# Cross-attention and FFN on one core: first batch by halves of its tokens, twelve early weight pieces, mask copied by ScalarE

### What is the reference?

```python
def attention(q, k, v, mask):           # q: layernorm(x), k = v = ctx
    xq = q.reshape(b, s, 8, 4, 16)
    xk = k.reshape(b, t, 8, 16); xv = v.reshape(b, t, 8, 16)
    scores = jnp.einsum('bsgrd,btgd->bgrst', xq, xk) / math.sqrt(16) + mask
    return jnp.einsum('bgrst,btgd->bsgrd', softmax(scores), xv).reshape(b, s, 512)

def ffn(x, w1, w1_scale, w3, w3_scale, w2, w2_scale):   # act_quant only divides by its scale and multiplies it back
    g = linear(x, w1, w1_scale); u = linear(x, w3, w3_scale)
    return linear(jax.nn.silu(g) * u, w2, w2_scale)

x = x + attention(layernorm(x), ctx, ctx, mask)
x = x + ffn(layernorm(x), ...)
```

### What does the change do?

Batch 0 is taken by halves of its tokens (128 tokens, all four octets) instead of by pairs of octets: maxima, shift, exponential, values and weighing of half j use only the tokens of j, and the maxima are no longer split into a high and a low part before they are turned. Part of the inverse root of batch 0's layernorms moves from GpSimd to VectorE. Twelve pieces instead of seven are prepared before step 0 or beside it; their high half is a copy by GpSimd, and eight of them stand in GpSimd's order before the roots of the second layernorm. The loads of keys, values and x are spread between the loads of weights. For six octets of batches 2 and 3 (all but the first of each), ScalarE copies the scaled mask into the score banks in place of the four matmuls of L400.

```diff
-EARLY = 7
+EARLY = 12
+MASKED = [q for q in OCTET_AT if q >= 2 * OCTS and q % OCTS]
@@ sync
-            sp.dma_start(mask_raw[:, :], mask).then_inc(in_mask, 16)
-            sp.dma_start(sel_raw[:, 0:HALVES, :], sel[:, 0:HALVES, :]).then_inc(in_sel, 16)
+            load_keys(0, range(2))
             sp.dma_start(scl[:, :, :, :], scales).then_inc(in_scl, 16)
             load_weights(0)
+            load_weights(1)
             load_values(0)
-            load_weights(1)
             load_x(1)
-            load_keys(1)
-            load_values(1)
-            load_weights(2)
-            load_x(2)
-            load_weights(3)
-            load_keys(2)
-            load_values(2)
-            load_weights(4)
-            load_x(3)
-            load_keys(3)
-            load_values(3)
-            for k in range(5, len(LOADS)):
+            for k in range(2, len(LOADS)):
                 load_weights(k)
+                if k in (5, 9):
+                    load_x((k + 3) // 4)
+                if k in (2, 6, 10):
+                    load_keys((k + 2) // 4, range(0, 2))
+                if k in (3, 7, 11):
+                    load_keys((k + 1) // 4, range(2, 4))
+                if k in (3, 8, 12):
+                    load_values((k + 1) // 4 if k == 3 else k // 4)
@@ tensor
+            half_scores(0)
+            half_shift(0)
+            half_scores(1)
+            half_shift(1)
+            for j in range(2):
+                for i in range(2):
+                    half_values(j, i)
...
+                if not masked(q):
+                    for r in range(4):
+                        if r == 3:
+                            pe.wait_ge(a_done, q)
+                        pe.matmul(s_ps[:, r, 0:S], select, mask_split[:, :], start=True, stop=False, skip_group_check=True)
                 for r in range(4):
+                    if masked(q) and r in (0, 3):
+                        pe.wait_ge(masks_in, 2 * MASKED.index(q) + 1 + (r == 3))
                     last = pe.matmul(s_ps[:, r, 0:S], keys(b, o, r), xn[32 * r:32 * r + 32, o, :], start=False, stop=False,
                                      skip_group_check=True)
@@ vector
+            def newton_of(k):
+                dve.wait_ge(ln_stat, k + 1)
+                dve.wait_ge(ln_root, k // 2 + 1)
+                link(dve.tensor_scalar(t, y, y, v, ALU.mult, ALU.mult))
+                link(dve.tensor_scalar(z, t, -0.5, 1.5, ALU.mult, ALU.add))
+                dve.tensor_scalar(rstd[:, k:k + 1], z, y, None, ALU.mult).then_inc(ln_rstd, 1)
@@ scalar
+            def masks_of(q):
+                act.wait_ge(e_done, q)
+                act.activation(s_ps[:, 0:3, 0:S], mask_sums.unsqueeze(1).broadcast_to([P, 3, S]), ACT.Copy).then_inc(masks_in, 1)
+            def last_mask_of(q):
+                act.wait_ge(a_done, q)
+                act.activation(s_ps[:, 3, 0:S], mask_sums, ACT.Copy).then_inc(masks_in, 1)
...
+            early(0, 1)
+            maximum_rows(0)
+            early(2)
+            maximum_rows(1)
+            act.activation(mask_sums, mask_raw[:, :], ACT.Copy, scale=1.0 / SCALE).then_inc(mask_scaled, 1)
+            half_exponent(0, 0)
+            half_exponent(0, 1)
+            early(3, 4)
+            half_exponent(1, 0)
+            half_exponent(1, 1)
+            early(5, 6, 7, 8, 9, 10)
             high_half(0, 0)
             high_half(0, 1)
+            early(11)
@@ gpsimd
+            def early(m):
+                k, kind = divmod(m, 3)
+                pool.wait_ge(wd_done[kind], OCTS * (k + 1))
+                pool.tensor_copy(w_hi[:, LOADS[k][1], kind, :, :], w_raw[:, kind, k % RAW, :, :]).then_inc(w_hi_done[kind], 1)
+                low(k, kind)
...
-            low(0, 0)
-            low(0, 1)
-            low(0, 2)
-            low(1, 0)
-            low(2, 0)
+            for m in range(8):
+                early(m)
             root_of(2)
             root_of(3)
-            low(1, 1)
-            low(1, 2)
-            for q in range(OCTS):
-                add_attention(q)
+            for m in range(8, EARLY):
+                early(m)
+            half_add(0)
+            half_add(1)
```

More of the change, by code:

```diff
@@ L96, with masked @@
 BACK = {back: norm for norm, (turn, back) in NORM_AT.items()}
+def masked(q):
+    return q in MASKED
 def build(nc, xq, xr, kd, vd, mask, sel, scales, w1, w3, w2, out):
@@ L187, in build @@
         ln_stat = sem("ln_stat")
+        ln_root = sem("ln_root")
         ln_rstd = sem("ln_rstd")
@@ L204, in build @@
         e_done = sem("e_done")
+        mask_scaled = sem("mask_scaled")
         v_done = sem("v_done")
@@ L223, in build, with half_exp, half_out @@
         FOURS = [s_ps, f_ps]
-        def o_bank(q):
-            return FOURS[q // 2][:, q % 2, :] if q < OCTS else s_ps[:, 3, :]
+        def half_exp(j, i):
+            return FOURS[j][:, :, i * S:(i + 1) * S], e[:, (2 * j + i) % 3, :, :]
+        def half_out(j):
+            return [s_ps[:, 2 - 2 * j + k, :] for k in range(2)]
         def t_bank(b, which, j):
@@ L234, in tokens, with key_rows @@
             return slice(b * S + j * TILE, b * S + (j + 1) * TILE)
+        def key_rows(b, r, w):
+            row = 32 * r + 16 * w
+            return kt[row:row + 16, b, :, :], kd[b].rearrange("(w r d) x (q t) -> w r d x q t", w=2, r=4, q=4)[w, r, :, :, r, :]
         block = ctx.enter_context(nc.Block())
@@ L243, in load_x, with load_keys @@
                     sp.dma_start(xs[:, :, tokens(b, j)], xr[b, :, :, j * TILE:(j + 1) * TILE]).then_inc(in_x[2 * b + j], 16)
-            def load_keys(b):
-                pairs = kd[b].rearrange("(w r d) x (q t) -> w r d x q t", w=2, r=4, q=4)
-                for r in range(4):
+            def load_keys(b, row_tiles):
+                for r in row_tiles:
                     for w in range(2):
-                        row = 32 * r + 16 * w
-                        sp.dma_start(kt[row:row + 16, b, :, :], pairs[w, r, :, :, r, :]).then_inc(in_k[b], 16)
+                        dst, src = key_rows(b, r, w)
+                        sp.dma_start(dst, src).then_inc(in_k[b], 16)
             def load_values(b):
@@ L346, in token_scores, with half_scores @@
                 last.then_inc(tok_done, 1)
[L348 to L355, removed]
-                for r in range(4):
-                    pe.matmul(banks[:, r, :].rearrange("p (i s) -> p i s", i=2), select,
-                              mask_split[:, :].unsqueeze(1).broadcast_to([P, 2, S]), start=True, stop=False, skip_group_check=True)
-                for i in range(2):
+            def half_scores(j):
+                banks = FOURS[j]
+                at = slice(j * TILE, (j + 1) * TILE)
+                pe.wait_ge(top_max, j + 1)
+                pe.transpose(banks[:, 3, 0:P], tops[:, j, :, :, :].rearrange("p r k z -> p (r k z)"), ident[:, :]).then_inc(top_turned, 1)
+                for r in range(4):
+                    if r == 3:
+                        pe.wait_ge(rows_done, j + 1)
+                    pe.matmul(banks[:, r, :].rearrange("p (o s) -> p o s", o=OCTS), select,
+                              mask_split[:, at].unsqueeze(1).broadcast_to([P, OCTS, TILE]), start=True, stop=False, skip_group_check=True)
+                for o in range(OCTS):
@@ L360, in pair_scores, with half_shift @@
                     for r in range(4):
-                        last = pe.matmul(banks[:, r, i * S:(i + 1) * S], keys(0, 2 * pair + i, r),
-                                         xn[32 * r:32 * r + 32, 2 * pair + i, :], start=False, stop=False, skip_group_check=True)
+                        last = pe.matmul(banks[:, r, o * TILE:(o + 1) * TILE], keys(0, o, r), xn[32 * r:32 * r + 32, o, at],
+                                         start=False, stop=False, skip_group_check=True)
                 last.then_inc(s_done, 2)
[L365 to L368, removed]
+            def half_shift(j):
+                if j == 0:
+                    pe.wait_ge(sel_done, 1)
+                at = slice(j * TILE, (j + 1) * TILE)
+                for o in range(OCTS):
@@ L369, in pair_shift @@
                     for r in range(4):
-                        last = pe.matmul(banks[:, r, i * S:(i + 1) * S], top_sel[:, r, 2 * q:2 * q + 2, :].rearrange("p w t -> p (w t)"),
-                                         top_rows, start=False, stop=True, skip_group_check=True)
+                        row = slice(32 * r, 32 * r + 32)
+                        last = pe.matmul(FOURS[j][:, r, o * TILE:(o + 1) * TILE],
+                                         top_sel[row, 2 * o:2 * o + 2, :].rearrange("p w t -> p (w t)"), top_rows[row, at],
+                                         start=False, stop=True, skip_group_check=True)
@@ L372, in pair_shift, with half_values @@
                 last.then_inc(sh_done, 2)
[L374 to L379, removed]
+            def half_values(j, i):
+                if (j, i) == (0, 0):
+                    pe.wait_ge(in_v[0], 16 * 4)
```

(151 more changed lines are left out.)

55 lines of the change are left out of this document (15 added, 40 removed).

### What did one profiled run look like?

The page is one execution under the profiler, slowest core; times in us unless marked ns, Lnnn a source line. Parts: engine busy times, 40 slices in busy tenths (PEclk is TensorE's granted clock), DMA queues, the critical chain, the costliest instruction groups (busy, mean ns, idle before and its releaser), DMA issues.

```text
span 345.6 us, 7410 instructions
## 1 busy us (share of the span) xinstructions
PE 324.3 (94%) x2767; PEld 294.9 (85%) x2767; DVE 183.2 (53%) x403; ACT 188.7 (55%) x526; POOL 182.2 (53%) x230
## 2 busy tenths in 40 slices
PE   7898688389999989999999999999999999999996
PEld 3666388379989989998999999899899999999995
DVE  2547666166785954557556635566664513333332
ACT  2358276489979822444756432374575413666640
POOL 5242857376877881235644840326536812466650
PEclk9999899969999999999999999999999999999999
DMA  6842135642554340103222230222321401232101
GB/s 180 232 119 83 37 89 156 192 109 80 137 150 109 93 132 22 63 30 84 71 65 61 62 93 0 66 54 65 94 64 30 123 31 63 63 91 93 33 1 61
DMA packets 30547, 29.20 MB, mean 84 GB/s; under 512 B 12720, under 2 KB 19376, under 8 KB 30512
## 3 DMA queue, kind: packets, MB, share of 16 engines
q1 hardware_dynamic: 28336, 28.47, 29.3%
q10 hardware_dynamic: 2176, 0.26, 0.5%
HBM read 26.63 MB, written 2.10 MB: 83 GB/s over the span
## 4 chain that ended last, share of the span: by engine, by line
PE 85%; DVE 3%; SPq 3%; POOL 2%; ACT 2%; issue 2%; DMA 1%; ACTq 1%; POOLq 0%; DVEq 0%
PE f_ps L456 16%; PE f_ps L458 15%; PE f_ps L457 15%; PE f_ps L474 8%; PE f_ps L475 7%; PE f_ps L476 7%; PE s_ps L423 2%; PE s_ps L402 2%; PE s_ps L425 2%; SPq L250 2%; PE s_ps L400 2%; PE s_ps L411 2%; PE s_ps L325 1%; ACTq L772 1%; PE s_ps L316 1%
## 5 line engine op out<-in xcount | busy, mean ns | idle before, releaser
L850 POOL TENSOR_TENSOR w_lo<-w_raw,w_hi 128x512 fp32r<-128x512 f32 x87 | 111.5, 1292 | 51.0 <-DVE w_hi L641 35.7
L456 PE MATMUL f_ps<-xn_hi,w_hi 128*128 128x256 f32 x448 | 129.9, 290 | 1.8 <-issue 1.4
L458 PE MATMUL f_ps<-xn_lo,w_hi 128*128 128x256 f32 x448 | 126.6, 282 | 0.0
L457 PE MATMUL f_ps<-xn_hi,w_lo 128*128 128x256 f32 x448 | 126.4, 282 | 0.0
L731 ACT ACTIVATE w_raw<-w_raw,scl 128x128 f32<-128x128 f32 x348 | 107.7, 390 | 7.7 <-DMA w_raw<-w_dram 7.7
L456 PEld LDWEIGHTS f_ps<-xn_hi,w_hi 128*128 128x128 f32 x448 | 85.4, 191 | 10.4 <-issue 9.8
L457 PEld LDWEIGHTS f_ps<-xn_hi,w_lo 128*128 128x128 f32 x448 | 85.5, 191 | 0.0
L458 PEld LDWEIGHTS f_ps<-xn_lo,w_hi 128*128 128x128 f32 x448 | 85.3, 190 | 0.0
L863 POOL TENSOR_TENSOR h_lo<-h,h_hi 128x256 fp32r<-128x256 f32 x56 | 41.4, 740 | 73.5 <-ACT h_hi L764 59.5
L618 DVE SCALAR_TENSOR_TENSOR tg<-th,f_ps 128x256 f32<-128x256 f32 x56 | 23.5, 420 | 84.3 <-ACT th L755 84.2
L474 PE MATMUL f_ps<-h_hi,w_hi 128*128 128x256 f32 x224 | 64.1, 286 | 0.0
(11 more groups left out here) (115 smaller groups left out, 302.4 us busy)
## 6 DMA issues: line engine op xcount, KB each, us to landing
w_raw<-w_dram SPq DMA_DIRECT2D x87, 256.0 KB, 2.7
xs<-xr_dram SPq DMA_DIRECT2D x8, 256.0 KB, 4.3
out_dram<-xs SPq DMA_DIRECT2D x8, 256.0 KB, 2.3
kt<-kd_dram SPq DMA_DIRECT2D x24, 32.0 KB, 2.7
kt<-kd_dram ACTq DMA_DIRECT2D x8, 32.0 KB, 4.6
vp<-vd_dram SPq DMA_DIRECT2D x16, 16.0 KB, 2.1
e<-mask_dram SPq DMA_DIRECT2D x1, 128.0 KB, 3.8
e<-sel_dram SPq DMA_DIRECT2D x1, 128.0 KB, 3.6
```

What stands on the lines that cost most here:

```text
L456: pe.matmul(dst, w_hi[:, ring, kind, o, :], xn_hi[:, b % 2, o, :], start=(o == 0), stop=False)
L457: pe.matmul(dst, w_lo[:, ring, kind, o, :], xn_hi[:, b % 2, o, :], start=False, stop=False)
L458: last = pe.matmul(dst, w_hi[:, ring, kind, o, :], xn_lo[:, b % 2, o, :], start=False, stop=(o == OCTS - 1))
L850: pool.tensor_tensor(w_lo[:, slot, kind, :, :], w_raw[:, kind, k % RAW, :, :], w_hi[:, slot, kind, :, :].bitcast(F32), ALU.subtract).then_ ...
```

### What were the times without the change?

| what | us |
|---|---|
| median of three runs | 347.16 |
| profiled execution, its own time | 347.44 |
| its span in the profile | 345.6 |
| TensorE busy | 324.3 |
| ScalarE / VectorE / GpSimd busy | 188.7 / 183.2 / 182.2 |
| TensorE's share of the chain that ended last | 85% |
| first FFN product starts at | 42.25 |
| TensorE busy from 60 to 70 us, of 10 us | 3.82 |
| TensorE busy from 144 to 223 us, of 79 us | 79.00 |
| TensorE busy from 240 to 316 us, of 76 us | 76.00 |

### Faster or slower?

Run time went down by 3.2%.

The changed kernel takes 335.84 us, the median of four runs (335.38 to 336.50), where the kernel before took 347.12 us on the same occasion: 11.3 us less, a ratio of 0.9681 with a 95% interval of 0.9658 to 0.9704. The profiled execution took 336.50 us, its span is 334.7 us.

What follows compares the result with a forecast made beforehand. TensorE was taken to set the time, at 85% of the chain that ended last. Sum: 347.2 - 7.8 (gap) + 1.5 (smaller wait) - 2.8 (mask) + 0.3 (copy waits) - 0.5 (start), about 338 us; range 333.5 to 343 us.

Steps and rivals of the forecast that it cites:

- The gap: TensorE's 5.8 us wait at 64 us, expected to close; with the low clock after it, 7.8 us together.
- a smaller wait: Allowance of 1.5 us for a smaller wait taking the place of the one at 64 us.
- the low clock: After the wait at 64 us, products take 0.21 us instead of 0.12 until 75.96 us; about 2 us in all.
- the five more early pieces: Five more pieces ready, named with the regrouped SyncE loads as grounds for the wait at 64 us to close.
- The mask: Six octets in full stages save 2.8 us of mask matmuls; 0.3 us charged for waits for ScalarE's copies.
- The start of the FFN: First FFN product 0.5 us earlier than 42.25 us, with GpSimd's roots near 38 us instead of 35.
- upper estimate: GpSimd's copy priced like a subtraction, 1.27 us; eight pieces before the roots then take 20 us from about 18 us.
- The strongest way to the other side: GpSimd delays the FFN 8 us, half the gap stays (3.9 us kept), mask gives 2.8: about 348.5 us; slower 0.03.

### Why was the prediction right?

The time was forecast at 338 us, from 333.5 to 343, and came at 335.84 us. The main cause of the gain is the order of the loads on the SyncE queue. In the kernel before, fourteen issues for x, keys and values of batch 3 stood ahead of a load of weights; ScalarE waited for those weights in front of an exponential, and TensorE stood idle for 5.8 us and then worked at the lower clock. The SyncE queue of the kernel before (start, us, issues) shows the fourteen, without a pause; the load of weights comes behind them at 62.16 us:

```profile
52.26 1.26 SPq L243 DMA_DIRECT2D xs<-xr_dram  x2
53.56 5.97 SPq L250 DMA_DIRECT2D kt<-kd_dram  x8
59.58 2.53 SPq L257 DMA_DIRECT2D vp<-vd_dram  x4
```

With only the new order put into the kernel before, it took 339.37 us instead of 346.77, 7.4 us less; with only the old order put back into the changed kernel, it took 341.04 us, 5.2 us more. In the traces two things make the second smaller: the changed kernel with the old order had a wait of 4.6 us, not 5.8 us, and TensorE's wait for batch 1's layernorm shrank from 2.5 to 1.4 us. What each is worth was not tried apart.

Point by point:

- **The gap: 7.8 us expected, 1.5 us of it given back to a smaller wait.** Net 6.3 us were forecast, and the steps in question (tanh of step 1 to step 4) became 6.05 us shorter. The mechanism was right, and so was its 2 us for the low clock, although the products at 0.21 us ended at 74.83 us in the kernel before and not at the 75.96 us that it names. That the five more early pieces help to close the gap was a wrong part of the reason: with seven instead of twelve the changed kernel took 333.03 us, 2.8 us less. The wait that took the gap's place was for batch 1's layernorm, whose roots stood behind those pieces on GpSimd.
- **The mask: 2.5 us expected.** With the mask added by matmuls in all octets the kernel took 338.00 us, so the copies are worth 2.2 us. The term was right, a little high.
- **The start of the FFN: 0.5 us earlier expected, 3.7 us measured (first product at 38.58 us instead of 42.25).** This was the term that was mis-sized. The forecast gave GpSimd's copy the price of its subtraction, 1.27 us, as an upper estimate, and so put the roots of the second layernorm near 38 us. The copy took 0.61 us and the root ran at 33.0 us; over eight pieces that is 5.3 us, about what the roots came earlier than forecast. Two other errors nearly cancelled: GpSimd began at 14.1 us and not at about 18 us, and then stood idle for 3.5 us between the pieces. From the roots to the first product the forecast left 3.8 us (38 to 41.75) where 5.6 us were measured, so that of the 5 us at the roots 3.2 us arrived at the product. With every early copy made twice, those behind the roots too, which restores about the forecast price, the first tanh came 4.1 us later, as late as in the kernel before (45.00 us against 44.64), and the kernel took 341.82 us. Upper estimates belong in the range; this one had gone into the middle of the sum.
- **Not foreseen: two thirds of the FFN's products became a little slower.** Two small buffers changed size, and all large buffers behind them moved. A step of the FFN without attention went from 4.286 to 4.314 us, all of it in the 24 products with the normalised input; with the old addresses put back it was 4.287 us again, and the kernel took 334.42 us, 1.4 us less.

That the total came within 2.2 us of the forecast is in part luck: the start gave 3.2 us more than the sum had for it, and the addresses took back 1.4 us that it did not have.

The pieces add up: 7.4 us from the order, 2.2 us from the mask and 6.1 us from the earlier start (tanh of step 0 at 38.57 us with seven early pieces, 44.64 us before), less 2.8 us for twelve pieces and 1.4 us for the addresses, is 11.5 us, where 11.3 us were measured. How the 6.1 us divide between the halves of batch 0, the root split over two engines and the earlier first loads was not tried apart.

The strongest way to the other side had been that GpSimd's queue holds the second layernorm back. GpSimd did hold it, by 1.8 us before the roots (33.0 us instead of the 31.2 us at which they began with seven pieces) and again for batch 1, but the gap closed fully and the halves had made room.

### What carries over to other kernels?

Before pieces of work are moved ahead of a stage, ask whose queue they stand in and what stands behind them: preparing five more pieces early cost 2.8 us, and reordering the DMA issues, which adds no work at all, gave 7.4 us. The Trainium skill (DMA: Bandwidth & Descriptors, section Anatomy of one DMA) says, where it describes DMAs issued by GpSimd, that any semaphore wait happens on the issuing sequencer before dispatch. The trace of the kernel before agrees for SyncE: its queue waited 209.8 us in all, 73 times, for low halves before loads of weights, and the eight key loads of batch 2, which wait for nothing, were issued at 41.85 us, directly behind a load of weights whose last part had waited so. The gap at 64 us had another cause on the same queue: the issues themselves, at some 0.6 us each, put one load of weights 9.9 us behind fourteen others that it had nothing to do with. So an in-order queue is worth reading issue by issue. When buffers change size, compare the time of an unchanged stage in both traces.

### What did the runs show of the hardware that was not expected?

The rate of TensorE's products depended on where the operands lie in SBUF. By the order of allocation the normalised input of the FFN lies 96 bytes lower in the changed kernel, its weights and the hidden activation 32 bytes lower; with the same 36 products of 128x256 in a step, a step took 4.314 us instead of 4.287, 0.6%. The difference is in the 24 products with the normalised input, 2.88 us instead of 2.85, some 1.2 ns for each; the 12 with the hidden activation, whose two operands both moved by 32 bytes, took 1.43 and 1.44 us. That points to the place of the normalised input, alone or together with that of the weights; moving one of them alone was not tried.

The busy time does not show it. The windows from 280 to 320 us, first of the changed kernel and then of the one with the old addresses:

```profile
280.00:320.00 40.00, 40.00 (x337) 40.00 (x336) 12.95 (x27) 24.90 (x76) 23.80 (x24) 1.00 0.21 60
```

```profile
280.00:320.00 40.00, 40.00 (x339) 40.00 (x338) 13.37 (x28) 25.38 (x78) 23.78 (x23) 1.00 0.21 60
```

Both are busy for all of 40 us at full clock; only the count differs, by two products, which is about the 0.6%. The Trainium skill (Perfetto Trace Analysis, section Identifying the Most-Contended Engine) says that TensorE's matmul busy share is not a good measure of how close a kernel is to its limit, because pipelined matmuls look smaller in the trace than they are. These rows agree in so far as the share is full in both kernels although their rates differ; here the busy share of the weight loads, one of the two measures that it names instead, is full in both as well.

The price of GpSimd's work on 128x512 depended on the operation: 0.61 us for a copy with rounding, 1.28 us for a subtraction of two tensors.
